# First stage, residual base and low-bit checks moved, and half of the value tiles as three rounded products, in a fused attention and feed-forward kernel on eight cores

## The diff under test

- ScalarE runs an exponential of one column before it waits for x.
- The second part of z goes to a bank of its own, and `zk` and `zv` are made in halves; the weights of pairs 0 and 1 arrive as two transfers, the second behind `wv`. Keys of pair 0 are made in two halves.
- Both maxima products of pair 0 stand ahead of the bound's product; `queries_lo(0)` moves behind the maxima, the low part of keys 0 behind the shift and in halves. Queries 1 get another half of their bank.
- Value tiles of the second half of the heads (part 1) are three rounded products; GpSimd makes the four halves of their operands, and the copy `fixed`.
- Low-bit reductions of groups 3, 4 and 5 leave the last step; the residual base moves from step 5 to steps 3 and 4, and `w3s` from step 4 to step 2.
- Identity products (`hid`, `b2`) move ahead of the first late norm; fillers: 2 more behind `turn_maxima(0)`, 1 more for h, (6, 6) becomes (8, 9), 2 more behind the turn of z2.

```diff
 
-START_PRODUCTS, FIRST_PRODUCTS = 12, 2
-NORM_PRODUCTS, TWO_NORMS_PRODUCTS, LAST_LAYER_PRODUCTS = 6, (6, 6), 2
+START_PRODUCTS, FIRST_PRODUCTS, TURN_PRODUCTS = 12, 2, 2
+H_PRODUCTS, NORM_PRODUCTS, TWO_NORMS_PRODUCTS, SPLIT_PRODUCTS = 1, 6, (8, 9), 2
 P_SHIFT = 4 * math.log(2.0) * ROOT
 
...
 FFN_PARTS = ((0, 3), (3, 6), (6, 8), (8, FFN_GROUPS))
-LOW_IN_STEP = {3: (0,), 4: (1,), 5: (2,), 6: (3, 4)}
+LOW_IN_STEP = {3: (0,), 4: (1,), 5: (2,)}
+LOW_BEHIND_STEPS = (3, 4)
 LOW_BY_ACT = (5, 6, 7, 8, 9)
...
 BOUND = 2
-WARM = 2
+WARM = 0
 K_BANK = {1: PV}
+K_HALF = (slice(0, 2 * P), slice(2 * P, 4 * P))
+Q_PART = {j: slice(0, OWN_TOKENS) for j in range(PAIRS)}
+Q_PART[1] = slice(OWN_TOKENS, 2 * OWN_TOKENS)
 
 
...
 FILL_BANK = 0
-ZT_K, ZT_Q = PV, SC + 1
+ZT_K, ZT_Q = (PV, 2), SC + 1
 
 
...
                 sp.dma_start(x[:, 0:QT, :], a["x"][:, 0:QT, :]).then_inc(x_in[0], 16)
-                sp.dma_start(w0[:], a["w0"]).then_inc(s["w0_in"], 16)
+                sp.dma_start(w0[:, 0], a["w0"][:, 0]).then_inc(s["w0_in"], 16)
                 sp.dma_start(wv[:], a["wv"]).then_inc(s["wv_in"], 16)
+                sp.dma_start(w0[:, 1], a["w0"][:, 1]).then_inc(s["w0b_in"], 16)
                 for part, (first, end) in enumerate(W_PARTS):
                     sp.dma_start(wqk[:, 1, first:end], a["wk"][:, first:end]).then_inc(wk_in[part], 16)
...
 
-                def whole_keys(j):
+                def first_keys():
+                    pe.wait_ge(s["zk_half"], 1)
+                    pe.matmul(ps[:, KB, K_HALF[0]], w0[:, 0, 1, :], zk[:, K_HALF[0]], start=True, stop=True)
                     pe.wait_ge(s["zk_made"], 1)
-                    if j:
-                        pe.wait_ge(s["zv_made"], 1)
-                    pe.matmul(ps[:, K_BANK.get(j, KB), :], w0[:, 1, tile(j)], zk[:], start=True, stop=True).then_inc(s["k_out"], 1)
+                    pe.matmul(ps[:, KB, K_HALF[1]], w0[:, 0, 1, :], zk[:, K_HALF[1]], start=True, stop=True).then_inc(s["k_out"], 1)
+
+                def second_keys():
+                    pe.matmul(ps[:, K_BANK[1], :], w0[:, 1, 1, :], zk[:], start=True, stop=True).then_inc(s["k_out"], 1)
 
                 def whole_queries(j):
...
+                    pe.wait_ge(s[("w0_in", "w0b_in")[j]], 16)
                     pe.wait_ge(s["zq_made"], 1)
                     if j:
-                        pe.wait_ge(s["q2_made"], j)
-                    pe.matmul(ps[:, QB, 0:OWN_TOKENS], w0[:, 0, tile(j)], zq[:], start=True, stop=True).then_inc(s["q_out"], 1)
+                        pe.wait_ge(s["q1_made"], j)
+                    pe.matmul(ps[:, QB, Q_PART[j]], w0[:, j, 0, :], zq[:], start=True, stop=True).then_inc(s["q_out"], 1)
 
...
                     t, part = V_TILES[n]
+                    if part:
+                        pe.wait_ge(s["wvl_made"], 1)
+                        pe.wait_ge(s["zvl_made"], 1)
+                        at = tile(t)
+                        split_product(ps[:, st_bank("v", n), :], ((zvh[:, at], wvh[:]), (zvh[:, at], wvl[:]), (zvl[:, at], wvh[:])))\
+                            .then_inc(s["v_out"], 1)
+                        return
                     pe.matmul(ps[:, st_bank("v", n), :], zv[:, tile(t)], wv[:, part * 512:part * 512 + 512],
                               start=True, stop=True).then_inc(s["v_out"], 1)
...
                     u = j % SLOTS
+                    if (j, c) == (0, 0):
+                        pe.wait_ge(s["k2_half"], 1)
+                    elif c == 0 or j == 0:
+                        pe.wait_ge(s["k2_made"], j + 1)
                     if c == 0:
-                        pe.wait_ge(s["k2_made"], j + 1)
                         pe.wait_ge(s["q2_made"], j + 1)
                         pe.wait_ge(s["shift_made"], j + 1)
...
 
-                def warm_up(count, columns=512):
+                def warm_up(count, bank):
                     for _ in range(count):
-                        pe.matmul(ps[:, WARM, 0:columns], calm[:, 0:P], calm[:, 0:columns], start=True, stop=True)
+                        pe.matmul(ps[:, bank, :], calm[:, 0:P], calm[:], start=True, stop=True)
 
                 pe.wait_ge(s["calm_set"], 1)
-                warm_up(START_PRODUCTS)
+                warm_up(START_PRODUCTS, WARM)
                 pe.wait_ge(s["ident_made"], 1)
                 pe.wait_ge(s["z_made"], 1)
-                for bank in (ZT_Q, ZT_K):
+                for part, bank in ((0, ZT_Q), (0, ZT_K[0]), (1, ZT_K[1])):
+                    if part:
+                        pe.wait_ge(s["z_made"], 2)
                     for t in range(2):
-                        ins = pe.transpose(ps[:, bank, tile(t)], z[:, t, :], ident[:])
-                    if bank == ZT_Q:
-                        ins.then_inc(s["z_turned"], 1)
-                pe.wait_ge(s["z_made"], 2)
-                for t in range(2, KT):
-                    ins = pe.transpose(ps[:, ZT_K, tile(t)], z[:, t, :], ident[:])
-                ins.then_inc(s["z_turned"], 1)
+                        ins = pe.transpose(ps[:, bank, tile(t)], z[:, 2 * part + t, :], ident[:])
+                    ins.then_inc(s["z_turned"], 1)
                 whole_queries(0)
-                whole_keys(0)
-                warm_up(FIRST_PRODUCTS, P)
+                first_keys()
+                warm_up(FIRST_PRODUCTS, WARM)
                 score_maxima(0, 0)
+                score_maxima(0, 1)
+                pe.wait_ge(s["zv_made"], 1)
                 pe.wait_ge(s["bound_parts"], 1)
                 pe.matmul(ps[:, BOUND, 0:1], ones[:], w_top[:], start=True, stop=True).then_inc(s["bound_out"], 1)
-                score_maxima(0, 1)
                 whole_queries(1)
-                whole_keys(1)
+                second_keys()
                 pe.wait_ge(s["v_scales_set"], 1)
                 value_tile(0)
                 turn_maxima(0)
+                warm_up(TURN_PRODUCTS, 0)
 
                 for i in range(LAST):
                     shifted(i, 0)
@@ -524,7 +543,14 @@
                 project_last(0)
                 project_last(1)
 
-                keep_warm(NORM_PRODUCTS, WARM)
+                pe.wait_ge(s["rows_in"], 16)
+                for t in range(QT):
+                    pe.matmul(ps[:, A_BANK[t], 0:D], ident[:], row("b2"), start=True, stop=False)
+                keep_warm(H_PRODUCTS, FILL_BANK)
+                for t in range(QT):
+                    pe.wait_ge(s["h_made"], t + 1)
+                    pe.matmul(ps[:, A_BANK[t], 0:D], ident[:], hid[:, t, :], start=False, stop=False)
+                keep_warm(NORM_PRODUCTS, FILL_BANK)
                 turn(y, YT_BANK, s["y_made"], s["y_turned"])
                 pe.wait_ge(s["mlp_in"], 32)
                 for o in range(2):
@@ -536,9 +562,6 @@
                     ins.then_inc(s["m1_out"], 1)
                 pe.wait_ge(s["low_found"], 1)
                 pe.matmul(ps[0:1, LOW_BANK, 0:P], low_top[:], ident[:], start=True, stop=True).then_inc(s["low_turned"], 1)
-                for t in range(QT):
-                    pe.matmul(ps[:, A_BANK[t], 0:D], ident[:], hid[:, t, :], start=True, stop=False)
-                    pe.matmul(ps[:, A_BANK[t], 0:D], ident[:], row("b2"), start=False, stop=False)
                 for k in range(2):
                     pe.wait_ge(s["m1_made"], k + 1)
                     for t in range(QT):
@@ -588,6 +611,7 @@
 
                     keep_warm(TWO_NORMS_PRODUCTS[1], FILL_BANK)
                     turn(z2, Z_BANK, s["z2_made"], s["z2_turned"])
+                    keep_warm(SPLIT_PRODUCTS, FILL_BANK)
                     pe.wait_ge(s["z2_hi"], 2)
                     for o in range(NB):
                         for g, bank, done in ((G_W1, o, "gate_out"), (G_W2, NB + o, "up_out")):
...
 
+                act.wait_ge(s["half_set"], 1)
+                act.activation(warm[:], half[:], ACT.Exp)
                 act.wait_ge(s["vec_in"], 16)
                 act.wait_ge(s["z_turned"], 1)
...
 
+                def value_inputs(part):
+                    act.wait_ge(s[("zk_half", "zk_made")[part]], 1)
+                    return act.activation(zv[:, K_HALF[part]], ps[:, ZT_K[part], 0:2 * P], ACT.Identity, bias=col("lnv_b"),
+                                          scale=col("lnv_s"))
+
+                value_inputs(0)
                 queries_in(0)
-                act.wait_ge(s["fixed_in_s"], 32)
-                act.activation(fixed[:], fixed_in[:], ACT.Copy).then_inc(s["fixed_made"], 1)
+                value_inputs(1).then_inc(s["zv_made"], 1)
                 keys_in(0)
                 act.wait_ge(s["zk_made"], 1)
-                act.activation(zv[:], ps[:, ZT_K, :], ACT.Identity, bias=col("lnv_b"), scale=col("lnv_s")).then_inc(s["zv_made"], 1)
                 act.activation(zkh[:], zk[:], ACT.Copy).then_inc(s["zkh_made"], 1)
                 act.wait_ge(s["zq_made"], 1)
                 act.activation(zqh[:], zq[:], ACT.Copy).then_inc(s["zqh_made"], 1)
+                queries_in(1)
                 weights_hi(0)
```

(76 more changed lines are left out.)

## The program it belongs to

```python
def block(x):                        # x: (4, 512, 128) float32
    h0 = layernorm(x)
    q = ln(h0, lnq_s, lnq_b) @ Wq + bq   # 16 heads of 64; k, v alike
    scores = q @ k.T / sqrt(128) + mask  # mask: -999 on the last key, for the first query alone
    att = softmax(scores) @ v
    h = att @ Wo + bo + h0
    a = gelu_tanh(ln(h, lnm_s, lnm_b) @ W1 + b1) @ W2 + b2 + h
    x1 = x + layernorm(a)
    z2 = layernorm(x1)
    f = silu(z2 @ w1.T * w1_s) * (z2 @ w2.T * w2_s)   # 128 -> 512, ternary weights
    g = gelu(f @ h1.T * h1_s)
    g = gelu(g @ h2.T * h2_s)
    return x1 + layernorm(g @ w3.T * w3_s)
```

## Baseline

| | before |
|---|---|
| time, median of 3 (lowest, highest) | 111.19 us (108.61, 111.29) |
| the profiled execution | 108.88 us |
| its span, slowest core | 107.2 us |
| spans of the 8 cores | 104.4 to 107.2 us |
| mean granted TensorE clock, slowest core | 0.979 |
| TensorE busy, share of span | 90.2 us, 84% |
| VectorE / ScalarE / GpSimd busy | 72.2 / 67.7 / 49.3 us |
| chain that ended last | TensorE 38%, VectorE 34%, issue 13%, ScalarE 6%, DMA 3% |

### Profiler output for the unedited kernel

How to read it: one execution, slowest core, us unless ns; L and a number is a source line. 1 busy time by engine, 2 the same in 40 slices (tenths; PEclk the granted TensorE clock), 3 DMA queues, 4 the chain that set the end, 5 groups by cost and what they waited for, 6 DMA issues and landing times.

```text
span 107.2 us, 2514 instructions; the slowest of 8 cores (104.4 to 107.2 us)
## 1 busy us (share of the span) xinstructions
PE 90.2 (84%) x954; PEld 67.9 (63%) x954; DVE 72.2 (67%) x171; ACT 67.7 (63%) x119; POOL 49.3 (46%) x59
## 2 busy tenths in 40 slices
PE   4984498898899999899899995899986985899940
PEld 1332162573778679678586894789944824798930
DVE  2283893976865849959959899658464294869252
ACT  0016944469889987787697688699584702934600
POOL 5070093025493998856829969980010040430020
PEclk9999967999999999999999999999999999999998
DMA  1996499998997000000000000000000000000001
GB/s 21 236 230 215 108 271 267 288 212 176 414 412 284 6 3 0 6 0 0 0 6 0 0 3 6 0 6 0 0 0 6 0 0 0 3 0 0 9 6 49
DMA packets 3638, 8.69 MB, mean 81 GB/s; under 512 B 670, under 2 KB 2088, under 8 KB 3624
## 3 DMA queue, kind: packets, MB, share of 16 engines
q1 hardware_dynamic: 3024, 8.26, 26.1%
q10 hardware_dynamic: 600, 0.24, 0.9%
HBM read 5.74 MB, written 0.13 MB: 55 GB/s over the span
## 4 chain that ended last, share of the span: by engine, by line
PE 38%; DVE 34%; issue 13%; ACT 6%; DMA 3%; POOL 2%; POOLq 1%; DVEq 0%; ACTq 0%
DVE negp L923 8%; PE ps L359 6%; PE ps L308 5%; DVE k L910 4%; DVE val L955 4%; DMA x<-in_x 3%; PE ps L270 3%; PE ps L326 3%; PE ps L432 3%; DVE q L915 3%; DVE att L942 2%; DVE attT L948 2%; PE ps L284 2%; PE ps L277 2%; PE ps L364 2%
## 5 line engine op out<-in xcount | busy, mean ns | idle before, releaser
L825 POOL TENSOR_TENSOR plo<-p,phi 128x512 f16<-128x512 f32 x28 | 31.9, 1162 | 17.8 <-ACT phi L649 17.8
L642 ACT ACTIVATE p<-ps 128x512 f32<-128x512 f32 x32 | 17.5, 595 | 8.4 <-PE ps L359 3.7
L923 DVE TENSOR_REDUCE negp<-ps 128x2 f32<-128x1024 f32 x16 | 19.5, 1221 | 1.7 <-PE ps L326 1.4
L649 ACT ACTIVATE phi<-p 128x1024 f16<-128x1024 f32 x14 | 14.8, 1060 | 0.6
L359 PE MATMUL ps<-q,k 64*128 64x256 f32 x192 | 15.2, 279 | 0.0
L359 PEld LDWEIGHTS ps<-q,k 64*128 64x128 f32 x192 | 14.3, 186 | 0.7 <-issue 0.2
L385 PE MATMUL ps<-val,phi 128*128 128x65 f16 x112 | 11.7, 193 | 0.0
L387 PE MATMUL ps<-val,phi 128*128 128x64 f16 x112 | 11.7, 194 | 0.0
L388 PE MATMUL ps<-val,plo 128*128 128x65 f16 x112 | 11.6, 192 | 0.0
L385 PEld LDWEIGHTS ps<-val,phi 128*128 128x128 f16 x112 | 10.2, 96 | 0.9
L387 PEld LDWEIGHTS ps<-val,phi 128*128 128x128 f16 x112 | 10.3, 97 | 0.1
(11 more groups left out here) (176 smaller groups left out, 211.1 us busy)
## 6 DMA issues: line engine op xcount, KB each, us to landing
wf<-in_wf SPq DMA_DIRECT2D x2, 768.0 KB, 7.2
wfr<-wf SPq DMA_DIRECT2D x2, 768.0 KB, 13.2
wf<-in_wf SPq DMA_DIRECT2D x2, 512.0 KB, 11.0
wfr<-wf SPq DMA_DIRECT2D x2, 512.0 KB, 11.5
w<-in_w SPq DMA_DIRECT2D x2, 256.0 KB, 8.7
wv<-in_wv SPq DMA_DIRECT2D x1, 512.0 KB, 5.8
wo<-in_wo SPq DMA_DIRECT2D x1, 512.0 KB, 13.4
wqk<-in_wk SPq DMA_DIRECT2D x2, 192.0 KB, 7.2
```

What stands on the lines that cost most here:

```text
L642: act.activation(p32[:, c, h, :], ps[:, st_bank("s", n), :], ACT.Exp, scale=1.0 / ROOT)\
L649: act.activation(phi[j % 2][:, c, :, :], p32[:, c, :, :], ACT.Copy).then_inc(s["phi_made"], 1)
L825: pool.tensor_tensor(plo[j % 2][:, c, h, :], p32[:, c, h, :], phi[j % 2][:, c, h, :], ALU.subtract)\
L923: dve.tensor_reduce(negp[:].rearrange("p (h w) -> p h w", h=2)[:, :, t], ps[:, bank:bank + 2, :], AX, ALU.max, negate=True).then_inc(s["ma ...
```

## Forecast, written ahead of the run

It saw one dependent chain: engine handoffs to 18.97 us, TensorE nearly full to about 68, then latency. 3.0 + 1.0 + 0.8 + 0.5 = 5.3 us, 4.8 kept, from 108.88 to 104.0 us, range 102.0 to 106.2.

## On the chip

Run time went down by 2.8%.

| | before | after |
|---|---|---|
| time, median | 108.71 us (10 runs) | 105.86 us (9 runs; 104.46 to 106.27) |
| ratio to before, with its 95% interval | | 0.9716 [0.9668, 0.9763] |
| the profiled execution, span of its slowest core | 108.88, 107.2 us | 105.48, 103.7 us |
| span of the median core, same execution | 106.5 us | 101.6 us |
| mean granted clock, slowest core | 0.979 | 0.984 |

The kernel became 2.85 us faster. The last row counts over all executions with clocks by core: 11 of the changed kernel, and 6 of the kernel before from the experiments' controls, without one in which a whole die ran at a clock of 0.82. In the traced executions exactly the cores under 0.987 have a stretch at a granted clock of 0.50 in the first stage; for the other executions the mean clock alone is on record.

What follows compares the result with a forecast made beforehand.

Steps and rivals of the forecast that it cites:

- buffers that might bind: Whole kernel: of the 5.3 us summed only 4.8 is kept, because buffers may bind next.
- The first stage: 3.0 us: Start, up to the first shifted score product: table load, half-clock second keys, new order and denser fillers give 3.0 us.
- The table load's 1.28 us would leave the chain: Start, behind the first transposes: the early exponential moves ScalarE's table load into the wait for x, about 1.3 us.
- GpSimd's new work falls where it is idle: Listed under the steps: GpSimd's added work falls where that engine is idle; no size of its own.
- Four rounded value tiles: 1.4 us of TensorE, 1.0 us of time: Steps: three overlapped rounded products cost some 0.75 us instead of 1.1 per tile; four give 1.4 us, 1.0 returned.
- The first shifted product at about 16 us: End of the start: the first shifted score product comes at about 16 us instead of 18.97.
- The last step without its reductions: 0.8 us: Last step: without low-bit reductions TensorE's 0.87 us wait for the maxima goes, counted as 0.8 us.
- Identity products out of the MLP: 0.5 us: End: identity products ending at 84.48 leave the stretch between the MLP products, 0.5 us.
- More fillers before the second norm cost nothing: End, before the second norm: more fillers just fit, taken as 0 us.

## Review

### Why the prediction was right in its direction and range, and too high in its sum

It forecast 104.0 us (102.0 to 106.2), faster; the time went from 108.71 to 105.86 us, a ratio of 0.9716. It had summed 5.3 us of gains and kept 4.8 against buffers that might bind; 2.85 came. That the range held, by 0.3 us, is in part luck: of five terms four were mis-sized, one of them too low, which hid part of the rest.

**The main cause of the gain.** Each core's chain got about 3 us shorter: in the median from 104.6 to 101.5 us in cores that stay at full clock, and from 106.6 to 103.95 us in cores that fall to half clock for a while. The time is the slowest core's, which is nearly always one that fell, so these 2.65 us make up most of the 2.85. 1.6 us of it lie behind the first shifted score product (88.2 to 86.6 us in every core): 0.9 from the identity products taken out of the MLP, 0.64 from the rounded value tiles, 0.5 from the low-bit reductions taken out of the last step, less 0.4 lost in the first step. The rest lies between the first transposes and that product: 0.9 us in the slowest cores (11.8 to 10.9 us), 1.5 in those at full clock (10.15 to 8.6 us). ScalarE's table load is the largest part of it that was measured: put back, it made the stage 0.9 us longer in the median. The two profiled executions differ by more, 3.4 us, as the transposes of their slowest cores start at 7.16 and 6.22 us; that moves from core to core with x's arrival, and no run tied it to the change.

**The main cause of the shortfall.** The slowest core still falls to half clock in the first stage, and GpSimd's new work helps to open the idle stretch behind which it falls.

- *The first stage: 3.0 us, of which 1.3 for the table load and the rest for the new order, denser fillers and TensorE's half clock, taken as gone.* This term failed, and it is the largest miss: 0.9 us in the slowest cores. In 10 of 11 executions the slowest core still shows the mean clock of one that fell; in the traced one it fell at about 12 us, behind a microsecond in which TensorE was busy 0.27 us, and there the second keys take 1.91 us as before. Cores fell less often, 16 of 88 against 35 of 48. The median core's 4.9 us (106.5 to 101.6) are a core that fell against one that did not; between cores at full clock it is 3.1. With six filler products in that idle stretch, and nothing else changed, none of 32 cores fell and the time was 104.81 us, though the median core became 1 us slower. The changed kernel was not run again beside them, so that the fillers alone did this is likely (a fallen core in 10 of 11 executions against none of 4) and not proven. (The Trainium skill, "TensorE: Matmul & The Clock Gate", section "HAM oscillation — how this bites in real kernels", tells of a TensorE that is throttled again behind waits for transfers; the trace agrees in that the clock is 1.00 ahead of the idle stretch and 0.50 behind it.)
- *The table load's 1.28 us would leave the chain.* Right for the chain, not shown for the time. The first activation comes 0.5 us behind the transposes instead of 1.8. With the load alone put back the first stage took 9.5 us, against 8.2 at best and 8.7 in the median, and the median core was 1.2 us slower, but the kernel took 105.02 us, since only 1 of 32 cores fell. The slowest of eight cores pays for a fall and not for an average.
- *GpSimd's new work falls where it is idle.* Wrong: GpSimd was idle, VectorE was not. While GpSimd rounds the value weights (0.62 and 1.27 us), and the keys behind them (1.26 us), VectorE's one-element operations for the bound take 0.5 to 1.1 us instead of 0.16, and end when GpSimd's operation ends. In the slowest core that is 1.7 us on three operations, and the bound's product stands 1.2 us later behind the transposes than in the best core (5.5 and 4.3 us). Without GpSimd's part and the rounded tiles they took 0.16 us (one of them 0.41), the first stage 8.22 to 8.45 us in all eight cores instead of 8.2 to 10.9. The transfer of the value weights has a part too: in four of the eight cores of the changed kernel VectorE waits 0.26 to 1.06 us for it. (The Trainium skill, "SBUF — State Buffer", section "Who interferes with whom": a VectorE instruction with two inputs in SBUF contends with a GpSimd instruction that reads SBUF. The trace agrees: the reduction of the value weights, with one input, keeps its 1.22 us beside GpSimd's 1.27 us; the two-input operations take up to 1.12 us.)
- *Four rounded value tiles: 1.4 us of TensorE, 1.0 us of time.* Mis-sized: 0.64 us, 0.16 for each tile, measured by making them plain again. The prediction took a large overlap off the three products and a small one off the two passes. At their mean lengths alone, three of 390 ns against two of 650, the difference is 0.13 us. With the tiles alone put back plain the kernel took 104.99 us, not more than with them.
- *The first shifted product at about 16 us.* 17.12 us in the slowest core, 14.9 in the median one. And 0.4 us of this returns: the first step takes 8.77 us instead of 8.33, as the low half of the first keys moved behind the shift and VectorE's other work of the step, behind it, stands late against the earlier product. That reason is read from the timeline; no run moved the low half back.
- *The last step without its reductions: 0.8 us.* Mis-sized: 0.5 us, measured by putting them back; a wait of 0.36 us for the maxima remains.
- *Identity products out of the MLP: 0.5 us.* Mis-sized to the other side: 0.9 us, again by putting them back. All four were on the chain, not only what stands behind the activation.
- *More fillers before the second norm cost nothing.* Right: 4.9 us from the MLP's first statistics to the first feed-forward product, as before.

Behind the first shifted product: 0.64 + 0.5 + 0.9 - 0.4 = 1.6 us, the measured difference. In the first stage what each further move (the low part of the queries, the order of the maxima, the halves) gave was not measured alone.

### What to carry to other kernels

When the time is the slowest of eight cores, read the clock and the span of every core before costing a stage: a gain on the chain counts only if it does not open an idle stretch of TensorE behind which one core falls to half clock (2.0 to 2.5 us here). Try to fill such a stretch first, then shorten what stands before it; the fillers have a price of their own, 1 us in the median core here. Before giving work to an idle GpSimd, look at what VectorE does meanwhile: a tiny two-input operation that starts beside GpSimd's instruction can last until that instruction ends.

### What the runs showed of the hardware that was not expected

- A VectorE operation with two inputs of one element per partition took 1.12 us beside a GpSimd subtraction of 1.27 us, and, with GpSimd's rounding of the value weights moved later, 1.18 us beside one of 1.26 us, against 0.16 us alone. Each ended within 0.03 us of GpSimd's operation.
- The fall to half clock is no fixed property of the program: the same kernel left 0 to 3 of 8 cores fallen in its 11 executions. Nor does the idle stretch decide it alone: in one execution of the kernel with the identity products put back, five cores stood idle for 1.12 to 1.13 us ahead of the bound's product, and one of them fell. In three traces with this first stage no core fell that had been idle there for 0.52 us or less (13 cores).
- Three rounded products of 512 columns took only 0.16 us less than the two passes of a plain product.
